# Attention states of a sequence in one group of column-tiled products, and the first output row's sum moved ahead of the last attention row's normalisation

**Trace summary.** How to read it: one execution, slowest core, us unless ns; L and a number is a source line. 1 busy time by engine, 2 the same in 40 slices (tenths; PEclk the granted TensorE clock), 3 DMA queues, 4 the chain that set the end, 5 groups by cost and what they waited for, 6 DMA issues and landing times.

```text
span 1103.7 us, 24166 instructions
## 1 busy us (share of the span) xinstructions
PE 1086.0 (98%) x9174; PEld 655.2 (59%) x9174; DVE 764.5 (69%) x1374; ACT 457.8 (41%) x823; POOL 206.5 (19%) x461
## 2 busy tenths in 40 slices
PE   8899999999999999999999999999999999999998
PEld 4456556565565655656565565655656556565654
DVE  6767678576776767767676775767857677676752
ACT  6751714417153271623617145180541715326131
POOL 2411302122030210302103021120212203021011
PEclk9999999999999999999999999999999999999999
DMA  7111202112021120201202011120211202120010
GB/s 220 35 53 35 76 14 56 39 43 67 14 57 38 52 57 24 57 33 52 52 26 83 5 52 52 34 76 14 57 38 48 62 14 57 38 57 14 10 29 20
DMA packets 90655, 51.34 MB, mean 47 GB/s; under 512 B 63120, under 2 KB 82320, under 8 KB 90640
## 3 DMA queue, kind: packets, MB, share of 16 engines
q1 hardware_dynamic: 90640, 51.14, 16.9%
HBM read 28.45 MB, written 8.39 MB: 33 GB/s over the span
## 4 chain that ended last, share of the span: by engine, by line
issue 66%; PE 16%; POOL 10%; DVE 5%; ACT 1%; POOLq 1%; DVEq 0%; ACTq 0%
PE ffn_ps L527 5%; PE att_ps L351 4%; POOL zc L1135 3%; POOL rs L1149 3%; PE ffn_ps L511 3%; PE s_ps L360 2%; POOL z_low L1140 2%; DVE zc L915 1%; POOL rs L1146 1%; DVE kf L909 1%; DVE qf L909 1%; DVE y L985 1%; POOL s_sb L1181 0%; PE s_ps L420 0%; PE att_ps L546 0%
## 5 line engine op out<-in xcount | busy, mean ns | idle before, releaser
L511 PE MATMUL ffn_ps<-h,w 128*128 128x512 f16 x2048 | 472.5, 379 | 0.0
L511 PEld LDWEIGHTS ffn_ps<-h,w 128*128 128x128 f16 x2048 | 193.2, 98 | 223.5 <-issue 17.3
L976 DVE SCALAR_TENSOR_TENSOR h<-ffn_ps,h 128x512 f16<-128x512 f32 x192 | 128.0, 680 | 136.8 <-ACT h L761 135.9
L761 ACT ACTIVATE h<-ffn_ps 128x512 f16<-128x512 f32 x192 | 109.9, 590 | 230.0 <-PE ffn_ps L511 229.4
L922 DVE TENSOR_TENSOR s_sb<-s_ps,causal 128x1024 f32<-128x1024 f32 x120 | 143.8, 1219 | 17.5 <-PE s_ps L409 17.5
L743 ACT ACTIVATE x1p<-x 128x256 f16<-128x256 f32 x64 | 26.6, 416 | 305.1 <-DVE x L961 305.1
L1146 POOL TENSOR_TENSOR rs<-mv,consts 128x1 f32<-128x1 f32 x64 | 12.5, 196 | 624.8 <-DVE mv L947 624.8
L527 PE MATMUL ffn_ps<-w,h 128*128 128x256 f16 x1024 | 117.1, 273 | 3.5 <-DVE y L985 3.5
L928 DVE RECIPROCAL den<-den 128x256 f32<-128x256 f32 x64 | 111.7, 1745 | 7.1 <-ACT den L733 7.1
L527 PEld LDWEIGHTS ffn_ps<-w,h 128*128 128x128 f16 x1024 | 98.9, 98 | 21.1 <-DVE y L985 7.6
L934 DVE TENSOR_TENSOR attn<-att_ps,den 128x256 f32<-128x256 f32 x64 | 27.2, 425 | 76.0 <-PE att_ps L473 75.9
(11 more groups left out here) (96 smaller groups left out, 1367.2 us busy)
## 6 DMA issues: line engine op xcount, KB each, us to landing
xt_sb<-x_t_dram SPq DMA_DIRECT2D x32, 256.0 KB, 2.9
xw_sb<-x_w_dram SPq DMA_DIRECT2D x16, 512.0 KB, 4.5
x_sb<-x_dram SPq DMA_DIRECT2D x64, 128.0 KB, 2.0
out_dram<-y SPq DMA_DIRECT2D x64, 128.0 KB, 1.7
h<-k_dram SPq DMA_DIRECT2D x1, 1024.0 KB, 8.9
x1t<-x1p SPq DMA_TRANSPOSE x64, 2.5
h<-k_dram SPq DMA_DIRECT2D x1, 512.0 KB, 6.3
kt_half<-k_half SPq DMA_TRANSPOSE x30, 2.8
```

Of the source, the lines that this page charges most:

```text
L511: mm = pe.matmul(ps[:], w1[:, d, m * P:(m + 1) * P], h1[:, h, d, :], start=(d == 0 and h == 0), stop=(d == FT - 1 and h == 1))
L761: act.activation(to[:, 0, m, :], of, ACT.Relu).then_inc(high_ready.sem, 1)
L976: dve.scalar_tensor_tensor(out=to[:, 1, m, :], in0=of, scalar=0.0, in1=to[:, 0, m, :], op0=ALU.max, op1=ALU.subtract).then_inc(low_ready.s ...
```

**Timings so far.**

| | before |
|---|---|
| time, median of 3 runs | 1106.29 us (1105.44 to 1106.7) |
| the profiled execution: its time / its span | 1105.5 us / 1103.7 us |
| granted TensorE clock | 0.997 |
| TensorE matmul busy | 1086.0 us, 98%, 9174 records |
| TensorE weight load busy | 655.2 us, 59% |
| VectorE busy | 764.5 us, 69%, 1374 |
| ScalarE busy | 457.8 us, 41% |
| GpSimd busy | 206.5 us, 19% |
| DMA queue 1, share of 16 engines | 16.9% |

**Reference program.**

```python
qf, kf = softplus(x @ Wq.T) + 1e-6, softplus(x @ Wk.T) + 1e-6
v = x @ Wv.T
for t in range(T):                       # per head
    kv = kv + outer(kf[t], v[t]); z = z + kf[t]
    out[t] = (qf[t] @ kv) / (qf[t] @ z + 1e-6)
x = layernorm(x + out @ Wo.T)
h = relu(s0 * (concat([x, -x]) @ sign(k0))) * 2
h = relu(s1 * (h @ sign(k1))) * 2
x = layernorm(x + s2 * (h @ sign(k2)))
```

**Modification.** The three states are computed in one place, by 24 matmuls. Each takes 32 columns of keys as weights and the values of the same 4 x 32 lanes as the moving side, only the 32 value columns that its head blocks need, and broadcasts them over every state that the chunk belongs to: chunk 0 adds to three states, chunk 1 to two, chunk 2 to one. The PSUM tile holds 192 columns instead of 256. One VectorE instruction spreads and masks all three states in place of three. In the loop steps the group stands behind the third output tile of the second hidden layer, where before the states stood around and inside it. In the opening it stands where state 0 stood. Apart from that, VectorE's `norm2(f, 0)` (the sum of the first output row and its statistics) moves ahead of `normalise1(b, C - 1)`, and `low_x1(b, C - 1)` now follows the latter directly.

```diff
--- before.py
+++ after.py
@@ -158,8 +158,10 @@
         s_ps = ctx.enter_context(nc.psum_tensor("s_ps", [P, PAIRS, 512], F32))
         proj_ps = [att_ps[0][:], att_ps[1][:], s_ps[:, 0, :], s_ps[:, 1, :]]
         h1_ps = [ffn_ps[0][:], ffn_ps[1][:], s_ps[:, 2, :], s_ps[:, 3, :]]
-        open_kv = ffn_ps[0][:, 0:G * P].rearrange("p (g t) -> p g t", g=G)
-        num_v = kv_v = att_ps[1][:, 0:G * P].rearrange("p (g t) -> p g t", g=G)
+        KV = (C - 1) * G
+        open_kv = ffn_ps[0][:, 0:KV * 2 * DH].rearrange("p (c g e) -> p c g e", c=C - 1, g=G)
+        kv_v = att_ps[1][:, 0:KV * 2 * DH].rearrange("p (c g e) -> p c g e", c=C - 1, g=G)
+        num_v = att_ps[1][:, 0:G * P].rearrange("p (g t) -> p g t", g=G)
 
 
         wk_in = [sem("wk_in0"), sem("wk_in1")]
@@ -200,8 +202,8 @@
         s_full = tally("s_full", C)
         s_done = tally("s_done", 2 * C)
         num_full = tally("num_full", C)
-        kv_full = tally("kv_full", C - 1)
-        kv_ready = tally("kv_ready", C - 1)
+        kv_full = tally("kv_full", 1)
+        kv_ready = tally("kv_ready", 1)
         den_ready = tally("den_ready", G)
         rden_ready = tally("rden_ready", C)
         attn_ready = tally("attn_ready", C)
@@ -429,30 +431,31 @@
                 pe.matmul(ps[:], blocks_r[:], z_high[:, g, :], start=True, stop=False)
                 pe.matmul(ps[:], blocks_r[:], z_low[:, g, :], start=False, stop=True).then_inc(att_full.sem, 1)
 
-            def state(b, c):
+            def states(b):
+
+
+                pe.wait_ge(den_ready.sem, den_ready.at(b, G))
+                pe.wait_ge(v_ready.sem, v_ready.at(b, C - 1))
+                pe.wait_ge(kt_ready.sem, kt_ready.at(b, G))
+                sum_kv(kv_v)
+
+            def sum_kv(ps):
+                for c in range(C - 1):
+                    for g in range(G):
+                        for a in range(PAIRS):
+                            v = vpad[:, c, g * PAIRS + a, :].rearrange("p (q e) -> p q e", e=DH)[:, 0:4:3, :]
+                            rows = slice(2 * DH * a, 2 * DH * (a + 1))
+                            mm = pe.matmul(ps[rows, c:C - 1, g, :].rearrange("p c (q e) -> p c q e", e=DH),
+                                           k_tok[:, c, g * P + 2 * DH * a:g * P + 2 * DH * (a + 1)],
+                                           v.unsqueeze(1).to_broadcast([P, C - 1 - c, 2, DH]),
+                                           start=(c == 0 and g == 0), stop=True, skip_group_check=True)
+                mm.then_inc(kv_full.sem, 1)
+
+            def weigh(b, c):
 
 
                 if c == 0:
-                    pe.wait_ge(den_ready.sem, den_ready.at(b, G))
-                    pe.wait_ge(v_ready.sem, v_ready.at(b, C - 1))
-                else:
-                    pe.wait_ge(kv_ready.sem, kv_ready.at(b, c))
-                pe.wait_ge(kt_ready.sem, kt_ready.at(b, G))
-                sum_kv(c, kv_v)
-
-            def sum_kv(c, ps):
-                for g in range(G):
-                    v = vpad[:, c, g * PAIRS:(g + 1) * PAIRS, :].rearrange(
-                        "p a (q e) -> p a q e", e=DH)[:, :, 0:4:3, :]
-                    mm = pe.matmul(ps[:, g, :], k_tok[:, c, g * P:(g + 1) * P], v,
-                                   start=(c == 0 and g == 0), stop=True, skip_group_check=True)
-                mm.then_inc(kv_full.sem, 1)
-
-            def weigh(b, c):
-
-
-                if c == 0:
-                    pe.wait_ge(kv_ready.sem, kv_ready.at(b, C - 1))
+                    pe.wait_ge(kv_ready.sem, kv_ready.at(b, 1))
                     pe.wait_ge(v_ready.sem, v_ready.at(b, C))
                 else:
                     pe.wait_ge(attn_ready.sem, attn_ready.at(b, c))
@@ -565,20 +568,15 @@
                 opening_scores(1, 0)
                 pe.wait_ge(wo_in, 16)
                 project_out(0, 0)
-                pe.wait_ge(k_kept, 2)
-                sum_kv(0, open_kv)
+                pe.wait_ge(k_kept, C - 1)
+                sum_kv(open_kv)
                 opening_scores(1, 1)
                 opening_weigh(1)
                 opening_scores(2, 0)
-                pe.wait_ge(kv_ready.sem, kv_ready.at(0, 1))
-                sum_kv(1, open_kv)
                 project_out(0, 1)
                 opening_scores(2, 1)
                 opening_weigh(2)
                 opening_scores(3, 0)
-                pe.wait_ge(kv_ready.sem, kv_ready.at(0, 2))
-                pe.wait_ge(k_kept, C - 1)
-                sum_kv(2, open_kv)
                 project_out(0, 2)
                 opening_scores(3, 1)
                 opening_weigh(3)
@@ -606,7 +604,7 @@
                 if c == 0:
                     pe.wait_ge(v_ready.sem, v_ready.at(0, C))
                 else:
-                    pe.wait_ge(kv_ready.sem, kv_ready.at(0, c))
+                    pe.wait_ge(kv_ready.sem, kv_ready.at(0, 1))
                     pe.wait_ge(attn_ready.sem, attn_ready.at(0, c))
                     weigh_state(c)
                 for g in range(G):
@@ -645,15 +643,10 @@
                     denominator(b, 4, 0)
                     denominator(b, 5, 1)
                 hidden2(f, 1)
-                if att:
-                    state(b, 0)
-                hidden2(f, 2, 0, FT // 2)
-                if att:
-                    state(b, 1)
-                hidden2(f, 2, FT // 2)
+                hidden2(f, 2)
                 if att:
                     scores_free(b, f)
-                    state(b, 2)
+                    states(b)
                     scores(0)
                 hidden2(f, 3)
                 for c in range(C):
@@ -933,10 +926,13 @@
                 dve.wait_ge(num_full.sem, num_full.at(b, c + 1))
                 dve.tensor_tensor(attn[:], num_v, den[:, :, c * P:(c + 1) * P], ALU.mult).then_inc(attn_ready.sem, 1)
 
-            def keep_state(b, c, ps=kv_v):
-                dve.wait_ge(kv_full.sem, kv_full.at(b, c + 1))
-                dve.tensor_tensor(kv_sb[:, c, :, :], ps, blocks[:].unsqueeze(1).to_broadcast([P, G, P]),
-                                  ALU.mult).then_inc(kv_ready.sem, 1)
+            def keep_states(b, ps=kv_v):
+
+                dve.wait_ge(kv_full.sem, kv_full.at(b, 1))
+                dve.tensor_tensor(kv_sb[:].rearrange("p c g (a e) -> p (c g) a e", a=PAIRS),
+                                  ps.rearrange("p c g e -> p (c g) e").unsqueeze(2).to_broadcast([P, KV, PAIRS, 2 * DH]),
+                                  blocks[:].rearrange("p (a e) -> p a e", a=PAIRS).unsqueeze(1)
+                                  .to_broadcast([P, KV, PAIRS, 2 * DH]), ALU.mult).then_inc(kv_ready.sem, 1)
 
             def statistics(b, c, r, st, mv, step_):
 
@@ -1010,7 +1006,7 @@
                 opening_mask(1, 0, 0)
                 dve.tensor_copy(blocks_r[:], blocks[:]).then_inc(blocks_ready, 1)
                 norm1(0, 0)
-                keep_state(0, 0, open_kv)
+                keep_states(0, open_kv)
                 opening_mask(1, 1, 0)
                 for c in range(1, C):
                     invert(0, c)
@@ -1018,7 +1014,6 @@
                     if c < C - 1:
                         opening_mask(c + 1, 0, 0)
                         normalise1(0, c - 1)
-                        keep_state(0, c, open_kv)
                         norm1(0, c)
                         low_x1(0, c - 1)
                         opening_mask(c + 1, 1, 0)
@@ -1064,12 +1059,10 @@
                     invert(b, 0)
                 low(f, 1, 1)
                 if att:
-                    keep_state(b, 0)
                     invert(b, 1)
-                    keep_state(b, 1)
                 low(f, 1, 2)
                 if att:
-                    keep_state(b, 2)
+                    keep_states(b)
                     mask_scores(b, 0, 0)
                     mask_scores(b, 0, 1)
                     invert(b, 2)
@@ -1090,10 +1083,9 @@
                     low(f, 1, 4 + c)
                     if att:
                         norm1(b, c)
+                norm2(f, 0)
                 if att:
                     normalise1(b, C - 1)
-                norm2(f, 0)
-                if att:
                     low_x1(b, C - 1)
                 for c in range(1, C):
                     norm2(f, c)
```

**Estimate beforehand.** TensorE, busy 98% of the span, was taken to bound the kernel. From 1106.3 us, 5.9 us for the end-of-step stall and 2.2 us for the states came off, with the opening at zero: 1098.2 us, between 1094 and 1103.

**Effect.** The edit saved 1.3% of the run time.

The changed kernel took 1090.79 us (median of 4 runs, 1090.74 to 1091.91) against 1105.87 us before: 15.1 us less, ratio 0.9865, 95% interval 0.985 to 0.988. The profiled execution's span is 1088.9 us at a granted clock of 1.0. The forecast was 1098.2 us, 8.1 us less than the 1106.3 us it started from, with a range of 1094 to 1103 us; the kernel came out faster than that range.

The account below looks back on a forecast made before the run.

Parts of the forecast that it names:

- TensorE bounds the kernel: Whole kernel: TensorE busy 98% of the span, so only TensorE time removed or an earlier TensorE start counts.
- The stall at the end of the step: Feed-forward output products, 15 loop steps: row 0's addition ahead of the normalisation removes row 2's 0.39 us stall, 5.9 us.
- The states: 15 loop steps: 48 short records at 25 ns, 1.2 us, replace three groups totalling 1.35 us; 2.2 us saved.
- The opening at zero: The opening, run once before the loop steps: its changed states were put at zero gain.
- The way to the other side: Loop steps: records start no faster than 34 ns, stall passes to row 3; 4 us added, 1110.3 us; slower: 0.05.

**Why the prediction was wrong, and where it was right.**

The direction was right, the size was not: 8.1 us were forecast and 15.1 us came. Of the 7.0 us between, 5.5 us are one term, the price of the column-tiled state products, and 1.0 to 1.2 us are the opening, which was put at zero. The time came from three places: 7.7 us from the states in the 15 loop steps, 6.1 us from the stall at the end of each step, and 1.0 to 1.2 us from the opening.

**TensorE bounds the kernel.** Right. TensorE was 98% busy before and 99% after. The step shortened by what TensorE was spared at two places, 0.40 us at the end of the step and 0.51 us at the states. VectorE's single masking, 0.95 us once in place of three times 0.40, did not bring it: a kernel that kept the single masking but had the states in three places spent as long on that stretch as the kernel before (8.31 and 8.34 us).

**The stall at the end of the step, 15 x 0.39 = 5.9 us.** Right. The prediction had read that the output products of row 2 waited for VectorE's addition of row 0, which stood behind an attention normalisation, and that the addition of row 1 would still be in time. With this reordering alone the kernel took 1099.65 us against 1105.09 us, and a step was 0.41 us shorter, 6.1 us in all. With it taken back alone, the 15 waits came back.

**The states, 15 x 0.15 = 2.2 us.** This is the step that failed. The prediction said that the cost of the 48 short records is set by the rate of starting them, took 25 ns each and got 1.2 us. They took 0.82 us, 17 ns each, and the change of the states moved 15 x 0.51 = 7.7 us. What sets the time is the columns streamed through each of the four column tiles, plus a changeover of the array between full and tiled products. Half of the streaming goes: 12 records of 128 columns on the full array, 1.28 us at 0.107 us each, become 48 of 64 columns on average, shared by four tiles, 0.64 us. With the same 48 records all widened to 96 columns the group took 1.13 us and the kernel 1095.98 us; with all narrowed to 32 columns, 0.56 us and 1086.81 us. The start rate that I had taken for a bound is not one down to 12 ns. A smaller part of the term was the old states' cost: the prediction counted three times 0.45 us, 1.35 us, and they took 0.44, 0.44 and 0.53 us, 1.41 us, since the last stood before tiled products.

The error came from how two groups of the trace before were read. They gave 34 ns a record for 128-column records in column tiles and 26 ns for short records on smaller tiles, and I took these for starting rates. The 34 ns are mostly streaming: 0.107 us shared by four tiles is 27 ns, and the rest is the pipeline's tail and the changeover, spread over 32 records. A rate has to be held against the time that the data alone needs before it is called a floor.

**The one place.** The prediction gave no weight to the states' being together, and this is the other half of the cause. With the same 48 records in three places the kernel took 1098.25 us, 7.5 us more, and the stretch of the step around the states was 8.31 us, nearly the 8.34 us of full-array states. Each visit to column tiles between full-array products cost about 0.25 us, 0.08 to 0.10 us going in and about 0.15 us coming out. Three visits cost 0.74 us. That takes back the 0.64 us saved in streaming, and with it about 0.10 us that a changeover ahead of the scores, which are tiled too, had cost all along. One visit costs 0.26 us, 0.08 us going in and 0.18 us coming out. Being together is worth something only to tiled products: the full-array states in three places took 0.44 us each where other full-array products followed, against 0.43 us of streaming. So the largest part of the measured outcome has this cause: half the streamed columns, at the price of one changeover and not of three, 0.51 us a step, 7.7 of the 15.1 us.

The Trainium skill, page TensorEngine Tiling (Array Packing), section Key Properties, says that changing the tiling mode drains TensorE; the trace agrees in that every changeover cost time, 0.23 to 0.26 us a visit. The Trainium skill, on the same page, section Instruction Overhead, gives each matmul an overhead of about 60 cycles. Worked out from that page alone, these one after another at 2.4 GHz would be an estimate of 1.2 us for the 48 records and of 0.6 us for the 24 matmuls that leave them. The 0.56 us of the records of 32 columns rule out the first and leave the second open.

**The opening at zero.** Off by about 1 us. With the opening's states as they were and all else as changed, the kernel took 1091.97 us against 1090.79 us, with overlapping intervals. In the profiled executions the granted clock was 0.57 between 36 and 40 us of the kernel before, 0.61 with the old opening in the changed kernel, and 1.00 in the changed kernel. But two kernels with the new opening had 0.68 and 0.74 there, and one had full clock there and fell to 0.50 later, between 44 and 48 us. The time from the first query projection to the first loop step was 36.71, 37.05 and 37.36 us in the three traces with the old states, all with a low clock in it. With the new states it was 35.09 and 35.08 us where the clock did not fall and 36.34 us where it was 0.68 (the kernel at 0.74 also waited 1.15 us for a load in this time). So both the states and the clock seem to have a part, and how much of this 1 us is which stays open: no trace has the old opening at full clock.

**The way to the other side,** that short records start no faster than 34 ns and that the stall is handed on from row 2's to row 3's products, did not happen in either half: the records started every 17 ns, and no wait for VectorE's additions was left in the loop steps.

The sum by the runs: 6.1 + 7.7 + about 1.2 = 15.0 us, of 15.1 measured.

**What to carry to other kernels.**

Price a group of small tiled matmuls by the columns that each tile streams, plus one changeover of the array's tiling for the group, and not by a rate taken from another group's mean; here that was 0.64 us and about 0.25 us for 48 records. Put tiled products together: cut in three, the same work gained nothing. Beside others that are tiled anyway should be the best place, since a changeover of about 0.10 us is already paid there, but no run put the whole group elsewhere. And where a TensorE product waits for another engine's last release of a bank, look at what stands ahead of that release on its engine: moving one addition ahead of a normalisation was worth 0.41 us in each step.

**What the runs showed of the hardware.**

- The changeover between full-array and column-tiled products cost 0.23, 0.26 and 0.25 us a visit in one trace, in both directions together. The matmul row shows no wait for it, as TensorE counts as busy; the starts of the neighbouring groups tell the price, and an idle time of 0.4 us of the weight loads ahead of each visit, put down to "issue", tells the place.
- Column-tiled f32 records of 32 columns with 128 rows of weights started every 12 ns on average, weight loads and the changeover out included (48 in 0.56 us).
- The granted clock fell to 0.50, the lower of its two levels (1.2 and 2.4 GHz), in the opening of six of the eight profiled executions, at a place that varied from kernel to kernel. Where the fall met the first key projections of a loop step, they took 6.32 us in place of 3.70 us. In the 4 us before the fall of the kernel before, TensorE had been busy 2.26 us; in the same 4 us of the changed kernel it was busy 2.33 us, and the clock stayed full.
